# Head of layer 2 in a graph kernel: the first gathered rows copied between two dense norms, and one step's scales moved behind the second mask

### What is the reference?

```python
def _layernorm(x, axis=-1, eps=1e-05):
    m = jnp.mean(x, axis=axis, keepdims=True)
    v = jnp.var(x, axis=axis, keepdims=True)
    return (x - m) / jnp.sqrt(v + eps)

# first block: h = x @ W_node.T + b; msg = (h[src] + e) @ W_msg.T + b; mean over the edges of each dst
x = _layernorm(x + _L0_gnn_ref(x, edge_attr_128, src, dst, ...), axis=-1)

def _rgat_layer(h, src, dst, edge_type, W, q, k, b):      # two layers, 8 relations
    n = h.shape[0]
    xw = jnp.einsum('nf,rfg->rng', h, W)
    out_j = xw[edge_type, src]
    out_i = xw[edge_type, dst]
    logits = jax.nn.leaky_relu((out_i @ q + out_j @ k)[:, 0], NEG_SLOPE)
    alpha = _segment_softmax(logits, dst, n)
    agg = jax.ops.segment_sum(alpha[:, None] * out_j, dst, num_segments=n)
    return agg + b                                         # relu after each layer
x = _layernorm(x + _L1_gnn_ref(x, ...), axis=-1)
```

### What does the change do?

In the dense steps at the head of a layer ScalarE now calls `head_step`, which for the last but one step of the head puts the copy of group 0's turned rows between the first and the second norm; before, the copy stood behind the squares and the root of the last head step. On VectorE the last head step leaves out its scales, and they are taken in slot n = 1, behind the second mask and the piece of step 33 that belongs to it. Both apply only to a head of two or more steps, so to layer 2 alone, where they touch steps 31 and 32.

```diff
@@ ScalarE
+                def head_step(k):
+                    if squared(k):
+                        bulk_squares(k)
+                    bulk_root(k)
+                    act.wait_ge(b_rs, k + 1)
+                    bulk_norm(k, 0)
+                    if k == K_M[j] - 2:
+                        rows_T(0)
+                    bulk_norm(k, 1)
+
                 for k in range(K_H[j], K_M[j] - 1):
-                    bulk_step(k)
+                    head_step(k)
...
                 bulk_root(k)
-                rows_T(0)
+                if K_M[j] - K_H[j] < 2:
+                    rows_T(0)
                 act.wait_ge(b_rs, k + 1)
@@ VectorE
-            def bulk_step(k, first=True):
+            def bulk_step(k, first=True, scaled=True):
...
-                bulk_scales(k, 0 if first else BR)
+                if scaled:
+                    bulk_scales(k, 0 if first else BR)
...
                 for k in range(K_H[j] + 1, K_M[j]):
-                    bulk_step(k)
+                    bulk_step(k, scaled=k < K_M[j] - 1)
...
                         piece(r, k)
+                        if n == 1 and K_M[j] - K_H[j] > 1:
+                            bulk_scales(k - 1)
```

### What did one profiled run look like?

How to read it: one execution, slowest core, us unless ns; L and a number is a source line. 1 busy time by engine, 2 the same in 40 slices (tenths; PEclk the granted TensorE clock), 3 DMA queues, 4 the chain that set the end, 5 groups by cost and what they waited for, 6 DMA issues and landing times.

```text
span 941.9 us, 10664 instructions
## 1 busy us (share of the span) xinstructions
PE 667.9 (71%) x3022; PEld 429.6 (46%) x3022; DVE 752.4 (80%) x1540; ACT 566.2 (60%) x1432; POOL 584.4 (62%) x506
## 2 busy tenths in 40 slices
PE   2747556755656499998998798439999789658720
PEld 2535444544544356555565454316565355324310
DVE  4599996997988787977987898658888779799950
ACT  1337856786668477655877587685866535334440
POOL 3777777777770687887800000178888748757874
PEclk9568877886676599997999899659999999899965
DMA  8276865756643323233633465433231331133210
GB/s 226 86 230 195 236 191 172 210 184 201 195 153 101 104 98 104 97 100 103 227 113 110 137 182 162 121 123 126 81 124 46 114 137 51 49 101 94 67 45 27
DMA packets 87766, 122.98 MB, mean 131 GB/s; under 512 B 14188, under 2 KB 66854, under 8 KB 87707
## 3 DMA queue, kind: packets, MB, share of 16 engines
q1 hardware_dynamic: 69483, 99.36, 33.8%
q0 software_dynamic: 15680, 21.55, 8.1%
q10 hardware_dynamic: 2544, 1.38, 0.6%
HBM read 87.79 MB, written 45.05 MB: 141 GB/s over the span
## 4 chain that ended last, share of the span: by engine, by line
PE 29%; DVE 27%; POOL 17%; ACT 10%; issue 9%; DMA 6%; SPq 1%; DVEq 0%; POOLq 0%; ACTq 0%
PE ps_y L742 17%; POOL xs L486 9%; POOL xd L486 6%; DVE work L1385 5%; DVE ys L1199 5%; ACT stage L826 4%; PE ps_k L732 3%; DVE st L1111 3%; DMA xs<-in_x,srcI 2%; DVE ys L1357 2%; DVE opT L1385 2%; PE ps_t L603 2%; PE ps_t L692 2%; DVE xd L1363 1%; POOL out L555 1%
## 5 line engine op out<-in xcount | busy, mean ns | idle before, releaser
L742 PE MATMUL ps_y<-work,wr 128*128 128x512 f32 (+1 forms) x528 | 231.5, 569 | 30.7 <-DVE work L1385 30.7
L486 POOL DMA_INDIRECT xs<-h_table,posI x98 | 129.2, 1318 | 163.5 <-DMA h_table<-ys 134.0
L826 ACT ACTIVATE stage<-stage,nm,rs 128x128 f32<-128x128 f32 x530 | 212.2, 482 | 15.3 <-DVE nm L1107 15.3
L486 POOL DMA_INDIRECT xs<-x_table,posI x98 | 131.9, 1346 | 59.7 <-DMA x_table<-xd 30.1
L1385 DVE SCALAR_TENSOR_TENSOR work<-typB,xs 128x896 f32<-128x896 uint8 x132 | 143.1, 1090 | 20.9 <-PE ps_y L742 8.8
L742 PEld LDWEIGHTS ps_y<-work,wr 128*128 128x128 f32 x528 | 98.8, 199 | 125.0 <-issue 67.6
L555 POOL DMA_INDIRECT out<-xd,outI x98 | 115.1, 1174 | 50.7 <-issue 27.1
L1111 DVE BATCH_NORM_STATS2 st<-stage 128x6 f32<-128x256 f32 x344 | 125.5, 418 | 15.9 <-DMA stage<-in_x 15.0
L486 POOL DMA_INDIRECT xs<-in_x,srcI x98 | 103.5, 1056 | 42.5 <-issue 28.9
L486 POOL DMA_INDIRECT xd<-in_x,dstG x98 | 102.9, 1050 | 30.2 <-issue 28.0
L742 PE MATMUL ps_y<-opT,wr 128*128 128x512 f32 (+1 forms) x256 | 110.4, 554 | 5.7 <-DVE opT L1385 5.7
(11 more groups left out here) (216 smaller groups left out, 1144.0 us busy)
## 6 DMA issues: line engine op xcount, KB each, us to landing
stage<-in_x SPq DMA_DIRECT2D x39, 640.0 KB, 4.2
out<-stage SPq DMA_DIRECT2D x39, 640.0 KB, 3.1
xs<-alpha_rows SPq DMA_DIRECT2D x28, 448.0 KB, 4.9
x_table<-xd SPq DMA_DIRECT2D x14, 448.0 KB, 3.1
h_table<-ys SPq DMA_DIRECT2D x14, 448.0 KB, 3.8
work<-in_src SPq DMA_DIRECT2D x13, 448.0 KB, 5.3
ys<-in_edge_attr SPq DMA_DIRECT2D x6, 896.0 KB, 9.0
sameB<-same_rows SPq DMA_DIRECT2D x42, 112.0 KB
```

Source lines behind the costliest of these rows:

```text
L486: nc.gpsimd.indirect_dma_start(out=buf[:, t, :], out_offset=None, in_=table, in_offset=bass.IndirectOffsetOnAxis(ap=idx[:, t:t + 1], axis= ...
L742: mm = pe.matmul(ps_y[:, u, lo:hi], wr[:, r, :], rows, start=(r == 0), stop=(r == R - 1))
L826: ins = a.activation(row, row, ACT.Identity, bias=nm[:, h, n:n + 1], scale=rs[:, h, n:n + 1])
```

### How long did it take before?

| | |
|---|---|
| time, median of 3 (lowest to highest) | 943.26 us (941.4 to 946.88) |
| profiled execution, its span | 943.76 us, 941.9 us |
| busy: PE, DVE, ACT, POOL | 667.9, 752.4, 566.2, 584.4 us |
| the chain that ended last, by engine | PE 29%, DVE 27%, POOL 17%, ACT 10%, issue 9%, DMA 6% |
| `work` masks on DVE, x132 | 143.1 us, 1090 ns each |
| dense norm rows on ACT, x530 | 212.2 us, 482 ns each |
| granted TensorE clock, mean | 0.846 |

### Did it help?

The edit hardly moved the run time (+0.44%).

The change makes the kernel slower by a little: 945.04 us against 940.46 us (medians of 42 runs each), ratio 1.0044 with a 95% interval of 1.003 to 1.0059, that is 4.1 us (2.8 to 5.5). The two medians themselves lie 4.6 us apart; the ratio and its interval leave out the slow runs, of which the kernel after had one in this series (952.77 us).

The account below looks back on a forecast made before the run. Layer 2's head was taken as bound by a ring through VectorE, ScalarE and the dense stage's store and load; +4.5 us for late masks and +0.5 for lost lead made 5 us, giving 948.3 us, range 944.5 to 952.5.

Parts of the forecast that it names:

- The early copy brings nothing: Head of layer 2: first mask starts near 626.1 us instead of 628.3, but the second waits for a load; nothing gained.
- The copy inside step 31 moves the load by 0.9 us: Layer 2's head: the 0.9 us copy moves the load's landing from 632.81 to about 633.7 us, second mask to 634.8.
- ScalarE idle, the next shift late by about 4.5 us: Step 32's scales come at about 637.1 us, ScalarE idles, VectorE's next shift waits until 641.0 instead of 636.47.
- The delay reaches the end: Behind layer 2's head: later masks move about 4.5 us, TensorE stands still, and little is given back by the end.
- VectorE's lost lead over TensorE, +0.5 us at the own queries: Some of VectorE's lead is lost, laid open at the own queries for another 0 to 2 us; counted as +0.5.
- The other side, 941 us by early products and masks in buffers: Layer 2's head: first products start some 4 us sooner, mask buffers hide the late shift, leaving about 941 us.

### Why the forecast of 948.3 us was right

**The main cause.** The kernel became 4.1 us slower (2.8 to 5.5) because step 32's scales now stand on VectorE behind a wait for a load: their input, the root (L817), was there at 626.75 us in the changed kernel, and they were taken (L1115) at 634.76.

```profile
626.43 0.32 ACT L817 ACTIVATE sd<-st,epsc 128x20 f32<-128x20 f32 x1
...
634.76 0.26 DVE L1115 RECIPROCAL rs<-sd 128x20 f32<-128x20 f32 x1
```

Times below called late are counted in each profile from the last store of layer 1's table. With the scales moved alone the kernel lost 6.1 us (4.1 to 8.2, an interval that overlaps the whole change's), and in its profile the fourth mask of layer 2 came 3.48 us late, where it came 4.26 us late with the whole change; the other 0.75 us are the copy's, by the later load. So the scales make some 3.5 us of the loss. With the scales moved only behind the first mask, ahead of that load's wait, and the copy behind the second norm, where it delays nothing, the ratio to the kernel before was 1.0014 (0.9985 to 1.0042) and all masks stood where they had been.

**The early copy brings nothing: right.** The argument was that the second mask is tied to a load, so that rows copied five microseconds earlier only lengthen VectorE's wait. It waited 6.42 us for the load in place of 3.45, and with the copy alone moved up, but behind the second norm, the ratio was 1.0009 (0.998 to 1.0038).

**The copy inside step 31 moves the load by 0.9 us: right.** Store and load are chained to the second norm of the step. Here the store's issue and the load behind it, from the chain of waits of the changed kernel (start, length, what):

```profile
625.20 3.11 DMA out<-stage
...
628.32 3.74 DMA stage<-in_x
```

The second mask was 0.75 us late in the changed kernel, and 1.03 us late with the copy alone moved between the two norms.

**ScalarE idle, the next shift late by about 4.5 us: right.** ScalarE stood idle for 8.51 us ahead of the late norm, the shift waited 3.02 us for it and came 4.25 us late, and the fourth mask 4.26 us.

**The delay reaches the end: right.** It was 4.21 us at the own queries, the next block of VectorE, 4.22 us at ScalarE's first exponential of layer 2, and 4.17 us at the end. TensorE has no slack behind the head: from 644 to 672 us of the kernel before, up to just ahead of the own queries, it was busy for 28.00 of 28 us, VectorE for 22.81.

**VectorE's lost lead over TensorE, +0.5 us at the own queries: wrong, and small.** Nothing was added between the first slots and the own queries; the delay at both is the same. The sum should have stopped at the 4.5 us of the late masks. The forecast difference was 5.0 us, the measured one 4.1; the forecast time is 3.3 us high mostly because it was counted from 943.26 us, a median of three runs, where the kernel before took 940.46 us in the longer series. The measured 945.04 us lies only 0.5 us inside the range, for that reason. Slower by over 0.5% had the largest chance, 0.55; the measured 0.44% falls within 0.5%, which had 0.39.

**What was not in the forecast: TensorE's clock.** The early copy splits TensorE's first work in layer 2 into short runs with pauses. In the kernel before the first product (relation 0) ran at 0.53, the next two, of slots 0 and 1, at 1.00, and the pause between these two was 1.93 us. In the changed kernel the same products stood apart, the last two by 5.15 us, and the clock had not risen before that pause. Here are the stretches of the changed kernel over the first product, slot 0, the pause and slot 1 (us; PE busy, granted clock, DMA share, GB/s):

```profile
621.84:625.20 3.36, 3.33 (x4) 0.50 0.04 10
625.20:629.10 3.90, 3.35 (x4) 0.50 0.47 182
629.10:634.23 5.13, 0.00 (x1) 0.50 0.46 141
634.23:637.37 3.14, 3.14 (x4) 0.50 0.02 5
```

The clock was at half, 1.2 GHz, and slot 1's product took 3.35 us, where it took 1.77 us at 2.4 GHz in the kernel before. In the changed kernel this costs nothing, because TensorE then waits 1.07 us for the late fourth mask: the two losses lie side by side and do not add. With the copy alone moved between the norms there is no late mask to hide it, and that profile lost 3.8 us at the first exponential, of which 2.9 by the clock; the median over its runs moved by 1.8 us (-0.4 to 3.8), which settles neither that cost nor its absence. The Trainium skill, "TensorE: Matmul & The Clock Gate", section "Part 1: The HAM clock gate (the "warmup" mystery)", says that "the default state is throttled, and activity releases the throttle", and that the number of slow matmuls differs from run to run of one kernel. The traces agree with the first: behind 8.22 us of idle time the kernel before ran its first product at 0.53 and, without a pause, the next at 1.00. On the second, no kernel was profiled more than once here; but in two kernels in which TensorE had the same work at the same times up to there (the copy behind the second norm, with the scales in their old place and behind the first mask), slot 0's product took 3.13 us in one and 2.52 in the other, and slot 1's 1.77 and 3.27.

**The other side, 941 us by early products and masks in buffers: wrong.** TensorE did start 5.06 us earlier, but it used up its only mask and then stood idle for 5.15 us; and the fourth mask, which waits for the shift, came 4.26 us late whatever buffers were free.

### What carries over to other kernels?

Before moving a short operation later in an engine's list, look what the list waits for in between: 0.45 us of scales moved behind a load's wait left ScalarE idle for 8.51 us and VectorE for another 3.02. Before moving one earlier, ask what bounds the consumer (here a load) and which store the moved operation now stands ahead of. Losses from two parts of one change need not add, and two equal sums need not have the same terms: run each part alone before one is declared harmless, and compare the terms.

### What did the runs show of the hardware?

- TensorE's clock at the head of layer 2: behind pauses of 1.54, 1.83 and 1.93 us ahead of slot 1 its product took 1.77 us (granted clock 1.00). Behind a pause of 2.48 us, with the clock still at 1.00 in the pause, one product took 3.27 us; behind 2.28 us ahead of slot 3 two products took 4.79 us for 3.38. Each of the two slow cases cost 1.4 to 1.5 us. With the copy alone between the norms and TensorE kept busy by 40 transposes of a constant, slot 1 ran at 0.89 behind a pause of 2.75 us and slot 2 at 0.50. So few cases give no rule.
- The gather of group 0 (seven indirect transfers) let its transposes start 15.05 us behind the last table store in the kernel before and 18.35 and 18.13 us in two other kernels with the same program up to there. In both the copy stood ahead of step 31's second norm, and ScalarE waited 1.31 and 1.08 us for the transposes; that much of the difference was handed on to the store and the load behind it.
